# Joint reads of the shifted rows, and a new order of all engines, in a cross-attention and expert kernel

### Which function is being tuned?

```python
def left_shift(x):                      # relative positions: row i starts i places earlier
    L = x.shape[-2]; M = x.shape[-1] - L
    flat = x.reshape(x.shape[:-2] + (-1,))
    idx = 2 * L - 1 + i * (M + L - 1) + j
    return jnp.where(j - i <= M - L, flat[..., idx], 0)
# attention, 16 heads of 8 columns, on layernorm(x), context ctx
ac = jnp.einsum('bhtd,bhsd->bhts', qh + b_u, kh)
bd = left_shift(jnp.einsum('bhtd,hmd->bhtm', qh + b_v, ph))
attn = softmax(where(mask, (ac + bd) / sqrt(8), -inf))
x = x + einsum('bhts,bhsd->bthd', attn, vh).reshape(b, t, 128) @ w_o
# one of 8 experts for each token, on layernorm(x)
idx = argmax(softmax(xf @ Wg + bg))
h = gelu(einsum('th,ehi->tei', xf, W1) + b1)
y = einsum('tei,eih->teh', h, W2) + b2
x = x + y[idx]
```

### What was edited?

The stores remain one for each unit. The reads of units 2 and 3, of 4 and 5 and of 6 and 7 are each one transfer for each half of the partitions, and wait for both stores; units 0 and 1 are read alone. SyncE's list has three stores ahead of the first read, and w1 is no longer asked for at the start but behind the last read, ahead of w2. The lists of the other four engines are new as well, and so are the numbers of the filler products (44 where there were 48).

```diff
--- before.py
+++ after.py
@@ -37,52 +37,51 @@
 L_WV, L_ONES, L_WO, L_WG, L_ORDER, L_OTHERS, L_BG, L_END = 0, 128, 192, 320, 328, 336, 344, 352
 
 
-UNITS = [(0, 1), (1, 2), (2, 3), (3, 4), (4, 5), (5, 6), (6, 7), (7, 8)]
 PE_ORDER = [
-    ("warm", 13), ("xT", 0), ("pos", 0), ("warm", 1), ("q", 0), ("xT", 1), ("G", 0), ("G", 1), ("warm", 1),
-    ("q", 1), ("k", 0), ("xT", 2), ("G", 2), ("G", 3), ("warm", 2), ("q", 2), ("warm", 3), ("G", 4), ("G", 5),
-    ("warm", 3), ("G", 6), ("v", 0), ("G", 7), ("S", 0), ("fill6", 2), ("S", 1), ("fill6", 5), ("S", 2),
-    ("fill6", 3), ("S", 3), ("fill6", 1), ("T", 0), ("fill6", 3), ("T", 1), ("S", 4), ("fill6", 2), ("PV", 0),
-    ("T", 2), ("fill7", 5), ("proj", 0), ("S", 5), ("T", 3), ("fill7", 4), ("PV", 1), ("S", 6), ("S", 7), ("T", 4),
-    ("x2T", 0), ("proj", 1), ("gate", 0), ("T", 5), ("U", 0), ("PV", 2), ("U", 1), ("T", 6), ("ohT", 0), ("T", 7),
-    ("x2T", 1), ("pick", 0), ("pick", 1), ("proj", 2), ("gate", 1), ("U", 2), ("PV", 3), ("U", 3), ("ohT", 1),
-    ("Y", 0), ("x2T", 2), ("pick", 2), ("proj", 3), ("pick", 3), ("gate", 2), ("Y", 1), ("U", 4), ("Y", 2),
-    ("ohT", 2), ("U", 5), ("pick", 4), ("x2T", 3), ("Y", 3), ("gate", 3), ("U", 6), ("Y", 4), ("ohT", 3),
-    ("pick", 5), ("U", 7), ("pick", 6), ("Y", 5), ("pick", 7), ("Y", 6), ("Y", 7),
+    ("warm", 13), ("xT", 0), ("pos", 0), ("warm", 1), ("q", 0), ("xT", 1), ("warm", 1), ("G", 0), ("G", 1),
+    ("q", 1), ("k", 0), ("xT", 2), ("G", 2), ("warm", 6), ("q", 2), ("G", 3), ("warm", 1), ("G", 4), ("v", 0),
+    ("G", 5), ("G", 6), ("fill6", 2), ("G", 7), ("fill6", 1), ("S", 0), ("S", 1), ("fill6", 9), ("T", 0), ("S", 2),
+    ("T", 1), ("S", 3), ("fill6", 1), ("PV", 0), ("S", 4), ("fill7", 7), ("proj", 0), ("T", 2), ("T", 3), ("S", 5),
+    ("fill7", 2), ("PV", 1), ("S", 6), ("x2T", 0), ("T", 4), ("gate", 0), ("S", 7), ("proj", 1), ("T", 5), ("U", 0),
+    ("PV", 2), ("T", 6), ("U", 1), ("ohT", 0), ("T", 7), ("pick", 0), ("x2T", 1), ("pick", 1), ("proj", 2),
+    ("gate", 1), ("U", 2), ("PV", 3), ("Y", 0), ("ohT", 1), ("U", 3), ("proj", 3), ("x2T", 2), ("Y", 1),
+    ("pick", 2), ("gate", 2), ("U", 4), ("pick", 3), ("U", 5), ("ohT", 2), ("Y", 2), ("pick", 4), ("x2T", 3),
+    ("Y", 3), ("pick", 5), ("gate", 3), ("U", 6), ("Y", 4), ("ohT", 3), ("U", 7), ("pick", 6), ("Y", 5),
+    ("pick", 7), ("Y", 6), ("Y", 7),
 ]
 DVE_ORDER = [
-    ("stats1", 0), ("stats1", 1), ("ln1", 0), ("stats1", 2), ("pblk", 0), ("ln1", 1), ("ln1", 2), ("gm", 0),
-    ("any", 0), ("gm", 1), ("gm", 2), ("gm", 3), ("gm", 4), ("gm", 5), ("gm", 6), ("gm", 7), ("add", 0), ("add", 1),
+    ("stats1", 0), ("stats1", 1), ("stats1", 2), ("ln1", 0), ("ln1", 1), ("ln1", 2), ("pblk", 0), ("gm", 0),
+    ("gm", 1), ("gm", 2), ("gm", 3), ("any", 0), ("gm", 4), ("gm", 5), ("gm", 6), ("gm", 7), ("add", 0), ("add", 1),
     ("add", 2), ("add", 3), ("rden", 0), ("att", 0), ("add", 4), ("x1", 0), ("bn2", 0), ("aggr2", 0), ("add", 5),
-    ("rden", 1), ("ln2", 0), ("att", 1), ("add", 6), ("x1", 1), ("bn2", 1), ("aggr2", 1), ("add", 7), ("top", 0),
-    ("key", 0), ("first", 0), ("ln2", 1), ("oh", 0), ("rden", 2), ("att", 2), ("x1", 2), ("top", 1), ("bn2", 2),
-    ("key", 1), ("aggr2", 2), ("first", 1), ("oh", 1), ("ln2", 2), ("rden", 3), ("att", 3), ("x1", 3), ("bn2", 3),
-    ("aggr2", 3), ("top", 2), ("key", 2), ("first", 2), ("oh", 2), ("y", 0), ("ln2", 3), ("top", 3), ("y", 1),
-    ("key", 3), ("first", 3), ("oh", 3), ("y", 2), ("y", 3),
+    ("ln2", 0), ("rden", 1), ("att", 1), ("add", 6), ("x1", 1), ("add", 7), ("top", 0), ("bn2", 1), ("key", 0),
+    ("first", 0), ("aggr2", 1), ("oh", 0), ("rden", 2), ("ln2", 1), ("att", 2), ("x1", 2), ("bn2", 2), ("top", 1),
+    ("key", 1), ("first", 1), ("aggr2", 2), ("oh", 1), ("rden", 3), ("att", 3), ("ln2", 2), ("x1", 3), ("bn2", 3),
+    ("aggr2", 3), ("top", 2), ("key", 2), ("first", 2), ("y", 0), ("oh", 2), ("ln2", 3), ("top", 3), ("key", 3),
+    ("first", 3), ("y", 1), ("oh", 3), ("y", 2), ("y", 3),
 ]
 ACT_ORDER = [
-    ("xTe", 0), ("qv", 0), ("xTe", 1), ("qu", 0), ("qu", 1), ("qv", 1), ("kblk", 0), ("xTe", 2), ("qv", 2),
-    ("kblk", 1), ("qu", 2), ("kblk", 2), ("kblk", 3), ("val", 0), ("exp", 0), ("exp", 1), ("pT", 0), ("pT", 1),
-    ("exp", 2), ("pT", 2), ("exp", 3), ("pT", 3), ("exp", 4), ("x2e", 0), ("exp", 5), ("pT", 4), ("pT", 5),
-    ("exp", 6), ("exp", 7), ("ohe", 0), ("x2e", 1), ("pT", 6), ("pT", 7), ("gelu", 0), ("ohe", 1), ("gelu", 1),
-    ("x2e", 2), ("gelu", 2), ("gelu", 3), ("ohe", 2), ("x2e", 3), ("gelu", 4), ("ohe", 3), ("gelu", 5), ("gelu", 6),
+    ("xTe", 0), ("qv", 0), ("xTe", 1), ("qu", 0), ("qv", 1), ("kblk", 0), ("kblk", 1), ("xTe", 2), ("qu", 1),
+    ("kblk", 2), ("qv", 2), ("kblk", 3), ("val", 0), ("qu", 2), ("exp", 0), ("exp", 1), ("pT", 0), ("pT", 1),
+    ("exp", 2), ("exp", 3), ("pT", 2), ("pT", 3), ("exp", 4), ("x2e", 0), ("exp", 5), ("pT", 4), ("pT", 5),
+    ("exp", 6), ("exp", 7), ("pT", 6), ("ohe", 0), ("pT", 7), ("x2e", 1), ("gelu", 0), ("ohe", 1), ("gelu", 1),
+    ("x2e", 2), ("gelu", 2), ("ohe", 2), ("gelu", 3), ("gelu", 4), ("x2e", 3), ("gelu", 5), ("ohe", 3), ("gelu", 6),
     ("gelu", 7),
 ]
 POOL_ORDER = [
-    ("root1", 0), ("root1", 1), ("root1", 2), ("mask", 0), ("bias", 0), ("block", 0), ("sub", 0), ("sub", 1),
-    ("sub", 2), ("sub", 3), ("sub", 4), ("root2", 0), ("sub", 5), ("sub", 6), ("root2", 1), ("sub", 7),
+    ("root1", 0), ("root1", 1), ("root1", 2), ("bias", 0), ("mask", 0), ("block", 0), ("sub", 0), ("sub", 1),
+    ("sub", 2), ("sub", 3), ("sub", 4), ("root2", 0), ("sub", 5), ("sub", 6), ("sub", 7), ("root2", 1),
     ("root2", 2), ("root2", 3),
 ]
 SP_ORDER = [
-    ("load", 0), ("store", 0), ("store", 1), ("store", 2), ("store", 3), ("shift", 0), ("shift", 1), ("shift", 2),
-    ("store", 4), ("store", 5), ("shift", 3), ("store", 6), ("shift", 4), ("store", 7), ("shift", 5), ("shift", 6),
-    ("shift", 7), ("load", 1),
+    ("store", 0), ("store", 1), ("store", 2), ("shift", 0), ("shift", 1), ("store", 3), ("store", 4), ("store", 5),
+    ("shift", 2), ("store", 6), ("store", 7), ("shift", 3), ("shift", 4), ("load", 0), ("load", 1),
 ]
 
 
 
 
 LN_TILES = ((0, 1), (1, 2), (2, 4))
+READS = ((0, 1), (1, 2), (2, 4), (4, 6), (6, 8))
 CHUNKS = ((0, 1, 0, 4), (0, 1, 4, 8), (1, 2, 0, 4), (1, 2, 4, 8), (2, 3, 0, 4), (2, 3, 4, 8), (3, 4, 0, 4), (3, 4, 4, 8))
 
 
@@ -221,19 +220,19 @@
                     dst, src, done = ((w1, w1_in, "w1_in"), (w2, w2_in, "w2_in"))[n]
                     sp.dma_start(dst[:], src).then_inc(S[done], 16)
                     continue
-                first, last = UNITS[n]
                 if what == "store":
-                    sp.wait_ge(S["gm"], last)
+                    sp.wait_ge(S["gm"], n + 1)
                     sp.wait_ge(S["zero_g"], 1)
-                    sp.dma_start(g_dram[first:last].rearrange("u p c -> p u c"), g_sb[:, first:last, :])\
-                      .then_inc(S[f"g_out{first}"], 16)
+                    sp.dma_start(g_dram[n], g_sb[:, n, :]).then_inc(S[f"g_out{n}"], 16)
                 elif what == "shift":
-                    sp.wait_ge(S[f"g_out{first}"], 16)
+                    first, last = READS[n]
+                    for u in range(first, last):
+                        sp.wait_ge(S[f"g_out{u}"], 16)
                     for bp in range(2):
                         rows = g_dram[first:last, 64 * bp:64 * bp + 64, 0:W]
                         skew = bass.AP(rows.tensor, rows.offset + T - 1,
                                        [[GROW - 1, T], [128 * GROW, last - first], [1, W]])
-                        sp.dma_start(bd[64 * bp:64 * bp + 64, first:last, :], skew).then_inc(S[f"bd{first}"], 16)
+                        sp.dma_start(bd[64 * bp:64 * bp + 64, first:last, :], skew).then_inc(S[f"bd{n}"], 16)
             for n in range(NT):
                 sp.wait_ge(S["y"], n + 1)
                 sp.dma_start(o_t[n], y[:, n, :]).then_inc(S["out"], 16)
@@ -399,7 +398,7 @@
                     dve.tensor_tensor(any_key[:, 2:3], any_key[:, 0:1], any_key[:, 1:2], ALU.mult).then_inc(S["any"], 1)
                 elif what == "add":
                     dve.wait_ge(S["S_ps"], u + 1)
-                    group = [a for a, b in UNITS if a <= u < b][0]
+                    group = [g for g, (a, b) in enumerate(READS) if a <= u < b][0]
                     dve.wait_ge(S[f"bd{group}"], 32)
                     for h in range(HU):
                         bank, at = ps[:, 2 * (u % 2) + h // HG, :], T * (h % HG)
```

### What did one profiled run look like?

The page is one execution under the profiler, slowest core; times in us unless marked ns, Lnnn a source line. Parts: engine busy times, 40 slices in busy tenths (PEclk is TensorE's granted clock), DMA queues, the critical chain, the costliest instruction groups (busy, mean ns, idle before and its releaser), DMA issues.

```text
span 61.7 us, 1727 instructions; the slowest of 8 cores (60.0 to 61.7 us)
## 1 busy us (share of the span) xinstructions
PE 55.5 (90%) x618; PEld 38.5 (62%) x618; DVE 33.2 (54%) x207; ACT 24.8 (40%) x50; POOL 23.8 (39%) x37
## 2 busy tenths in 40 slices
PE   3999209999999999999999989999999999999950
PEld 1244106554463235647457469989899999999930
DVE  0054087781839697405996999985764810500110
ACT  0901203819643044552442077239948014044300
POOL 6945048888991647620095154600300300000000
PEclk9999999999999999999999999999999999999999
DMA  0677881359999988867882000000000010020101
GB/s 0 202 142 118 210 341 68 142 208 346 110 193 304 281 261 168 257 145 227 93 291 93 8 5 11 5 0 0 11 0 0 0 43 0 0 53 0 37 6 43
DMA packets 4696, 6.82 MB, mean 111 GB/s; under 512 B 752, under 2 KB 2256, under 8 KB 4688
## 3 DMA queue, kind: packets, MB, share of 16 engines
q1 hardware_dynamic: 4400, 6.45, 39.2%
q10 hardware_dynamic: 288, 0.27, 1.3%
HBM read 4.29 MB, written 2.42 MB: 109 GB/s over the span
## 4 chain that ended last, share of the span: by engine, by line
PE 80%; DMA 10%; DVE 3%; ACT 1%; SPq 1%; issue 1%
PE ps L603 13%; PE ps L628 12%; DMA x_in<-in_x 10%; PE ps L538 8%; PE ps L553 7%; PE ps L471 6%; PE ps L516 6%; PE ps L566 4%; PE ps L467 4%; PE ps L475 3%; PE ps L614 3%; PE ps L572 3%; PE ps L531 3%; PE ps L504 2%; PE ps L498 1%; SPq L213 1%
## 5 line engine op out<-in xcount | busy, mean ns | idle before, releaser
L295 POOL TENSOR_TENSOR sc<-sc,top_s 128x512 f32<-128x512 f32 x8 | 8.3, 1042 | 11.5 <-DVE top_s L406 11.5
L406 DVE CUSTOM_DVE_ANT_0 sc<-ps,bd 128x64 f32<-128x64 f32 x64 | 10.0, 220 | 1.0 <-DMA bd<-shifted_rows 0.3
L603 PE MATMUL ps<-x2T,w 128*128 128x128 f32 x64 | 9.0, 283 | 0.0
L628 PE MATMUL ps<-w,hm 128*128 128x128 f32 x64 | 8.6, 280 | 0.0
L467 PE MATMUL ps<-warm 128*128 128x512 bf16 x23 | 7.6, 462 | 1.0 <-POOL warm L244 1.0
L603 PEld LDWEIGHTS ps<-x2T,w 128*128 128x128 f32 x64 | 7.8, 192 | 0.2
L628 PEld LDWEIGHTS ps<-w,hm 128*128 128x128 f32 x64 | 7.8, 192 | 0.0
L388 DVE TENSOR_TENSOR g_sb<-ps,po 128x512 f32<-128x512 f32 x8 | 5.3, 689 | 3.4 <-PE ps L516 3.4
L343 ACT ACTIVATE sc<-sc 128x512 f32<-128x512 f32 x8 | 5.0, 626 | 5.2 <-POOL sc L295 5.2
L346 ACT ACTIVATE probT<-ps 128x512 f32<-128x512 f32 x8 | 4.7, 597 | 4.8 <-PE ps L553 4.8
L410 DVE RECIPROCAL rden<-ps 128x128 f32<-128x128 f32 x4 | 3.8, 956 | 3.6 <-PE ps L572 3.5
(11 more groups left out here) (84 smaller groups left out, 83.0 us busy)
## 6 DMA issues: line engine op xcount, KB each, us to landing
shifted_rows<-g_sb SPq DMA_DIRECT2D x8, 264.0 KB, 3.1
bd<-shifted_rows SPq DMA_DIRECT2D x16, 128.0 KB, 3.7
w<-in_w SPq DMA_DIRECT2D x2, 512.0 KB, 7.0
k_in<-in_kin SPq DMA_DIRECT2D x1, 320.0 KB, 6.9
out<-y SPq DMA_DIRECT2D x4, 64.0 KB, 1.6
lt<-in_late SPq DMA_DIRECT2D x1, 176.0 KB, 6.6
fr<-in_front ACTq DMA_DIRECT2D x1, 131.0 KB, 3.1
x_in<-in_x SPq DMA_DIRECT2D x2, 64.0 KB, 3.0
```

The lines of the kernel that those rows point to most:

```text
L295: pool.tensor_tensor(sc[:, u, :, :], sc[:, u, :, :], top_s[:, u, :].unsqueeze(2).broadcast_to([128, HU, T]), ALU.subtract)\
L406: dve.tensor_tensor_reduce(sc[:, u, h, :], bank[:, at:at + T], bd[:, u, T * h:T * h + T], 1.0, -3.0e38, ALU.add, ALU.max, top_s[:, u, h:h ...
L603: pe.matmul(hid_ps[n % 4][:, at:at + cols], w1[:, e * D:(e + 1) * D], x2T[:, t0:t1, :].rearrange("k t c -> k (t c)"), start=(e == e0), sto ...
L628: pe.matmul(y_ps[t % 2], hm[:, t, e, :], w2[:, e * D:(e + 1) * D], start=(e == 0), stop=False)
```

### How long did it take before?

| | |
|---|---|
| median of 3 runs | 63.16 us (63.15 to 64.55) |
| profiled execution, its own time | 63.49 us |
| span of its slowest core | 61.7 us (cores: 60.0 to 61.7) |
| TensorE busy | 55.5 us (90%) |
| VectorE, ScalarE, GpSimd busy | 33.2, 24.8, 23.8 us |
| chain that ended last | TensorE 80%, DMA 10%, VectorE 3% |
| granted TensorE clock, mean | 0.999 to 1.000 on all cores |

### What was predicted before the run?

TensorE was taken to bound the kernel from the first G product on. 63.2 - 1.2 (fillers) - 0.5 (stop in front of U) + 0.9 (later first G product) gave 62.4 us, range 61.1 to 64.0.

### Faster or slower?

Change in run time: +5.1%.

The changed kernel takes 66.75 us (66.10 to 67.38) where the kernel before takes 63.16 in the same comparison (63.06 to 64.55): a ratio of 1.051, 95% interval 1.042 to 1.059. An execution takes as long as its slowest core's span and 1.8 us more, and ratios are formed from executions left over when strongly disturbed ones are dropped, so that a median over all executions can differ from what a ratio says. The spans and granted clocks of the eight cores in the profiled execution (66.54 us) come first.

A forecast was written before the change was run, and what follows sets the result against it.

The forecast's parts named there:

- a delay of 0.9 us: In the opening: VectorE's statistics of the last x tile and later pblk start the first G product some 0.9 us later.
- The five fillers let go: Behind the first G product: 29 filler products where the old order had 34, taking 1.2 us off TensorE.
- a stop in front of the first expert products: Late, in front of U: TensorE's stop, with an exponential on ScalarE, may close, for up to 0.5 us more.
- a read of twice the size: Joint read of units 2 and 3: 3.7 us or somewhat more to land, in near 24.5 us.
- the seven fillers in front of the first projection: On TensorE: the wait for the joint read of units 2 and 3 should vanish into these filler products.
- The forecast's way to the slow side: Joint read of units 2 and 3 lands 2 us later, holding both adds and the first attention output: 64.6 us.
- The saved issues: On SyncE: sixteen half reads become ten, at 0.67 us of issue each; helps only through fillers let go.
- w1 asked for behind them near 24 us: Load of w1 behind the reads: in by 32 us, ahead of U at 36.
- The faster opening: At the start: a gain, given no size, that should about cancel small new stops elsewhere in the new order.
- the stores would land sooner: First stores: taking w1 from the opening may let them land sooner; no size given.

### Why was the prediction wrong?

The forecast was 62.4 us, 1% faster, and the kernel takes 66.75, 5% slower. The main cause is VectorE's new opening: the first normalisation stands behind the statistics of the last x tile, and the product pblk behind all three normalisations. With these entries alone put back, the changed kernel took 63.14 us, a ratio to the kernel before of 1.000 (0.995 to 1.004); that is the whole of the 3.6 us. (Over all executions of the kernel before beside it, of which 11 of 21 had a core with a fallen clock, the median was 64.32.)

**The opening was priced as a delay of 0.9 us, and its effect on the clock was left out.** The delay was right: on an undisturbed core the first position product starts 2.85 us behind the last x tile's statistics where it started 1.89 behind them, 0.96 later. But the first transpose, which ran at 5.4 to 6.2 us in the kernel before, now waits for the slowest of the three x transfers, with only fillers ahead of it. VectorE works in the order of its list, so it couldn't run this normalisation, whose inputs were there at 4.50 us, until the statistics of the last x tile, which came at 7.36, were done. On the core that set the time TensorE was idle from 5.87 to 8.59 us, and its granted clock went from full to 0.50 and stayed there to 15 us. Half of full speed is 1.2 GHz. The forecast had no term for this. (The Trainium skill, "TensorE: Matmul & The Clock Gate", section "Part 1: The HAM clock gate", says that a gate passes half or all of the pulses by how busy the engine has been; the 0.50 in the trace agrees.) That core's span is 57.4 us from the last tile's statistics to its end, against 54.8 to 55.0 on the four cores of the same execution that had neither a fallen clock nor a stop by a read: about 2.5 us for the clock.

**That it is the clock, and not only the late start, was shown by keeping the one and removing the other.** With the late opening kept, single reads and six more fillers in front of the first transpose, no core lost its clock in four executions, and the kernel took 64.25 us; with 13 fillers it took 66.87. With VectorE's opening as before and the same reads it took 62.91. So of what the late opening costs, about 2.6 us is the clock and 1.3 us the late start with the added fillers. (The kernel with 13 fillers ran on another chip than these two; on both the kernel before took 63.2 to 63.3 us where no core lost its clock.) The other way round, moving one entry of VectorE's list in the kernel before, and nothing else, brought 65.87 us, 3.8% more.

**A maximum over eight cores was forecast from the chain of one.** The kernel before also loses the clock, on 20 of 240 cores in 30 executions. In the changed kernel it is 14 of 40, and every execution had one. A chance that rises from one core in twelve to one in three moves the slowest of eight by the full price of the event, while most of the cores keep their times: seven of the eight ended at 60.3 to 61.7 us. The trace of before had a sign of the risk, a wait of TensorE of 2.6 us in the opening on cores 1 and 7, though it cost no clock there. Core 7:

```profile
PE ps L483 <- DVE xn L378: 2.6, 1, 2.6
```

The prediction didn't ask what stood in front of it.

**The five fillers let go were counted right, but what came back ahead of the first scores was not.** From the first score product to the end the changed kernel is 1.25 us shorter on an undisturbed core, near the forecast 1.2 to 1.7. The forecast's 0.5 us of this, for a stop in front of the first expert products, was more than there was: the exponential of 0.53 us ran in part beside the gate's product, and TensorE stood still for 0.3 us there. That stop is gone, and one of 0.3 us for an exponential has come earlier. From the first position product to the first score product the changed kernel takes 9.98 us where it took 8.90: one filler more (0.3 us), position products that take 4.05 us in all where they took 3.78, smaller differences in the products between them, and a new wait of 0.3 us for VectorE's masking. With the opening and the reads put back, what is left of the change is worth 0.5% (ratio 0.995, 0.992 to 0.999).

**The joint reads were sized too small, and their wait met the wrong fillers.** The forecast had 3.7 us "or somewhat more" for a read of twice the size and hid the wait behind the seven fillers in front of the first projection. A joint half read lands after 4.6 to 5.8 us (medians of the eight cores). On the six cores at full clock where the adds waited for it, the read of units 2 and 3 let them start 16.0 to 17.5 us behind the first position product, where the forecast comes to 14.1 (in near 24.5, the first position product near 10.4). The fillers stand behind the scores of unit 4, and these wait for the maximum of unit 2 themselves, so they couldn't cover it: three of eight cores show a stop of 0.5 to 0.8 us there. On the others the fillers and transposes ahead of these scores were enough. This is a small cause at most as things stand: with single reads alone the time stayed at 66.87 us, and with the opening mended single reads are worth about 0.2 us (62.91 against 63.14; ratios 0.995 and 1.000, whose intervals just overlap). It grows when TensorE comes to it earlier: with 19 fillers and joint reads the stop was 1.7 and 1.8 us on two cores, and the clock fell there. On one of these the first score product started at 20.5 us and the adds could go on at 29.2; on the core of the changed kernel that lost its clock these were 22.7 and 29.3. The forecast's way to the slow side was this read landing 2 us late, for 64.6 us. It did land 1.9 to 3.4 us late on six cores at full clock, but that cost a stop of 0.8 us at most, and it isn't what made the 66.75.

**The saved issues were right, the waits of the reads were not counted.** The forecast had 0.67 us of issue for every half read, joint or single, and w1 asked for behind them near 24 us. An issue did take 0.6 us. But a joint read waits for two stores, and everything behind it in SyncE's list waits with it: SyncE waited 3.4 to 5.7 us on its cores for stores to land where it had waited 1.1 to 3.7 in the kernel before, and asked for w1 at 26.8 to 32.1 us. With VectorE's opening as before it was 2.1 to 5.7 us with joint and 2.2 at most with single reads. No wait of TensorE for w1 shows on any core, so this cost nothing there.

**The faster opening came about, and was drowned.** With w1 no longer asked for at the start, the last x tile's statistics started at 5.5 to 7.4 us (mean of eight cores 5.87) where they started at 5.8 to 7.6 (mean 6.54). These are two single executions, so the 0.7 us isn't shown to be w1's; a kernel with w1 alone moved wasn't run. That the stores would land sooner for it didn't show: by the medians of the cores they took 3.2 to 4.7 us to land, against 2.7 to 4.4.

What stays open: which idle time costs the clock. Its length alone doesn't decide. In the kernel before, 2.6 us cost nothing on two cores, and 2.4 us cost nothing with the opening put back; in other runs 1.2 to 1.9 us in front of the first late transpose was followed by a fall. Nor is there more of it: over the eight cores this wait adds up to 9.2 us in the kernel before and to 8.9 in the changed one. What differs is its place. Before, the first tile's transpose and products were done ahead of it, and the first position product started 0.3 us behind the transpose that had waited; in the changed kernel it starts 1.6 us behind it at full clock. Whether this is what decides isn't shown. What is shown is that these entries of the list bring the falls, and that six more fillers in front take them away.

### What carries over to other kernels?

In an engine that works through a list, an entry that waits for the slowest transfer holds all that stands behind it, even work whose inputs have long been there; look first at which entries of a new order stand behind a load. Price an idle time of TensorE early in the kernel twice, as a delay and as a risk of several microseconds at half clock, and price that risk for the slowest of all cores and not for the typical one. Fillers cover a late transfer only if nothing ahead of them waits for it.

### What did the runs show of the hardware?

The clock falls by core, not by die or chip: in one execution core 6 ran at 0.50 for some 6.8 us while the seven others kept 1.00. In the fallen stretch fp32 products take up to twice their time: two products of 512 columns 1.71 us against 0.86 on the other cores, eight position products 1.22 us against 0.81. The fall doesn't always come inside the idle time: with the first normalisation late in the kernel before, core 0's transpose ran at 8.14 us at full clock and the clock fell after 9 us, with TensorE busy again. A skewed read of twice the bytes took 1.4 to 1.9 times as long to land (medians of the cores 4.6 to 5.8 us against 2.9 to 3.6), though both moved rows of the same length; the short ones went out first, and how much of the difference is their place in the queue isn't shown. Its issue took SyncE as long as that of a single one (1.27 us for two joint halves, 1.29 for two single ones in the kernel before).
